# The triangular mask of the diagonal score tiles, written into PSUM by ScalarE instead of added by a matmul

**Profiler page.** The page is one execution under the profiler, slowest core; times in us unless marked ns, Lnnn a source line. Parts: engine busy times, 40 slices in busy tenths (PEclk is TensorE's granted clock), DMA queues, the critical chain, the costliest instruction groups (busy, mean ns, idle before and its releaser), DMA issues.

```text
span 1257.4 us, 22193 instructions
## 1 busy us (share of the span) xinstructions
PE 1107.9 (88%) x7590; PEld 607.5 (48%) x7590; DVE 974.0 (77%) x2573; ACT 643.3 (51%) x1249; POOL 691.9 (55%) x615
## 2 busy tenths in 40 slices
PE   5787886789999999999999999999999999999842
PEld 3554554344555545454555454545455545555421
DVE  5997995556878787878787878888888878787542
ACT  4777885245455554545544545454545454545410
POOL 4676775023555565656555564656565655555653
PEclk8998998689999999999999999999999999999965
DMA  6323341657373746364646565655546374643000
GB/s 192 126 85 116 95 109 21 97 78 103 55 105 61 97 61 94 61 94 60 95 72 89 75 91 76 94 73 82 84 72 94 61 108 62 95 65 48 11 9 8
DMA packets 74528, 99.74 MB, mean 79 GB/s; under 512 B 8240, under 2 KB 35280, under 8 KB 74416
## 3 DMA queue, kind: packets, MB, share of 16 engines
q1 hardware_dynamic: 74416, 98.32, 47.8%
HBM read 21.36 MB, written 4.19 MB: 20 GB/s over the span
## 4 chain that ended last, share of the span: by engine, by line
PE 53%; DVE 23%; DMA 10%; POOL 5%; issue 5%; ACT 2%; SPq 1%; POOLq 0%; DVEq 0%; ACTq 0%
PE b_p L1226 10%; PE b_out L1263 9%; PE b_p L1243 7%; PE b_sum L1276 6%; DVE b_p L945 6%; DMA QS_low<-mrow 5%; DMA QS_high<-q 4%; PE b_tail L1364 3%; PE b_p L1246 3%; PE b_hp L613 2%; PE b_tail L1214 2%; PE b_p L1231 2%; DVE e L368 2%; DVE fx L1027 2%; DVE s_row_max L950 2%
## 5 line engine op out<-in xcount | busy, mean ns | idle before, releaser
L945 DVE CUSTOM_DVE_ANT_0 b_p<-b_p,causal 128x512 f32<-128x512 f32 (+1 forms) x512 | 316.7, 634 | 122.1 <-PE b_p L1226 121.9
L899 POOL TENSOR_TENSOR s_prob<-s_prob,s_prob_j 128x512 f32<-128x512 f32 x192 | 254.5, 1348 | 211.1 <-PE b_out L1263 205.9
L1204 ACT ACTIVATE s_prob_j<-b_p 128x512 f32<-128x512 f32 x384 | 219.8, 595 | 164.7 <-PE b_p L1243 110.5
L1204 ACT ACTIVATE s_prob<-b_p 128x512 f32<-128x512 f32 x256 | 152.5, 597 | 242.7 <-PE b_p L1243 144.2
L1226 PE MATMUL b_p<-KS,QS_low 96*128 96x256 f32 (+3 forms) x512 | 175.7, 401 | 21.8 <-DVE s_row_max L945 17.6
L1226 PE MATMUL b_p<-KS,QS_high 96*128 96x256 f32 (+3 forms) x512 | 157.4, 364 | 0.8
L950 DVE TENSOR_REDUCE s_row_max<-b_p 128x2 f32<-128x512 f32 (+1 forms) x192 | 132.0, 687 | 33.6 <-PE b_p L1231 32.7
L1226 PEld LDWEIGHTS b_p<-KS,QS_low 96*128 96x128 f32 x512 | 89.9, 196 | 134.3 <-DVE s_row_max L945 52.2
L1243 PE MATMUL b_p<-QS_low,KS 98*128 98x512 f32 x320 | 141.0, 441 | 10.5 <-DMA QS_low<-mrow 10.5
L1243 PE MATMUL b_p<-QS_high,KS 98*128 98x512 f32 x320 | 142.2, 446 | 1.9 <-ACT s_prob_j L1204 1.4
L1226 PEld LDWEIGHTS b_p<-KS,QS_high 96*128 96x128 f32 x512 | 88.3, 190 | 81.1 <-DVE s_row_max L950 26.8
(11 more groups left out here) (170 smaller groups left out, 2082.9 us busy)
## 6 DMA issues: line engine op xcount, KB each, us to landing
QS_low<-q SPq DMA_DIRECT2D x96, 256.0 KB, 5.6
QS_high<-q SPq DMA_DIRECT2D x96, 256.0 KB, 6.7
adj<-in_adj SPq DMA_DIRECT2D x16, 1024.0 KB, 5.4
KS<-s SPq DMA_DIRECT2D x48, 256.0 KB, 5.6
live<-live SPq DMA_DIRECT2D x64, 128.0 KB, 8.6
x_all<-in_x SPq DMA_DIRECT2D x16, 256.0 KB, 5.7
out<-fo SPq DMA_DIRECT2D x16, 256.0 KB, 5.2
QS_low<-mrow SPq DMA_DIRECT2D x32, 16.0 KB
```

What stands on the lines that cost most here:

```text
L899: nc.gpsimd.tensor_tensor(to, to, prob_j[:, v - T], ALU.add).then_inc(S["added"], 1)
L945: nc.vector.tensor_tensor_reduce(out=src, in0=src, in1=k["causal"][:, N - width:N], scale=1.0, scalar=-3e38, op0=ALU.add, op1=ALU.max, acc ...
L1204: nc.scalar.activation(prob(h, v).rearrange("p e q -> p (e q)"), b_p2[:, v % 2], ACT.Exp, scale=SCALE).then_inc(S["p2_exp"], 1)
```

**Starting point.**

| what | value |
|---|---|
| median of 3 runs | 1259.56 us (1258.79 to 1263.16) |
| the profiled execution's own time | 1259.14 us |
| its span in the profile | 1257.4 us |
| TensorE matmul busy | 1107.9 us (88%), 7590 instructions |
| VectorE busy | 974.0 us (77%) |
| ScalarE busy | 643.3 us (51%) |
| GpSimd busy | 691.9 us (55%) |
| stretch 600 to 1000 us, busy of 400 us | TensorE 380.88, VectorE 332.12, ScalarE 202.11, GpSimd 230.73 us |
| granted TensorE clock, 600 to 1000 us | 1.00 |

**Task.**

```python
q = jnp.einsum('bnsd,neod->bneso', sx, wq)
k = jnp.einsum('bnsd,nod->bnso', sx, wk)
v = jnp.einsum('bnsd,nod->bnso', sx, wv)
causal = jnp.where(jnp.tril(jnp.ones((s, s), bool)), 0.0, -jnp.inf).astype(x.dtype)
scores = jnp.einsum('bnesd,bntd->bnest', q, k) * d ** 0.5 + causal
att = jax.nn.softmax(scores, axis=-1)
qkv = jnp.einsum('bnest,bntd->bnesd', att, v)
```

**Modification.** ScalarE copies the mask, four times side by side, into a pass 2 bank as soon as the bank's exponential is done, whenever the next unit of that bank is a diagonal one. That unit's score matmul then waits for the copy and accumulates onto it (`start=False`), and the mask matmul is left out. The very first diagonal unit of the kernel keeps the mask matmul.

```diff
@@ act
+            def seed(h, v):
+
+                following = h.g * UNITS2 + v + 2
+                g, w = following // UNITS2, following % UNITS2
+                j, i = unit_pass2(w)
+                if i == j and g < B * NH:
+                    act.wait_ge(S["p2_exp"], following - 1)
+                    nc.scalar.activation(b_p2[:, w % 2].rearrange("p (e q) -> p e q", e=NE), bcast(k["causalT"][:], 1, NE),
+                                         ACT.Copy).then_inc(S["seeded"], 1)
...
                             nc.scalar.activation(prob(h, v).rearrange("p e q -> p (e q)"), b_p2[:, v % 2], ACT.Exp,
                                                  scale=SCALE).then_inc(S["p2_exp"], 1)
+                            seed(h, v)
                         between(bt, n, u)
@@ pe, scores_pass2
-                wait(pe, S["p2_exp"], h.g * UNITS2 + v - 1)
+                seeded = i == j and h.g * UNITS2 + v > 0
+                if seeded:
+                    pe.wait_ge(S["seeded"], h.g * T + j)
+                else:
+                    wait(pe, S["p2_exp"], h.g * UNITS2 + v - 1)
                 if v == 0:
                     pe.wait_ge(qm_in[h.n], (h.bt.num + 1) * 16)
                 ins = nc.tensor.matmul(bank, KS[:, h.bt.par, h.n, P * j:P * j + P], QS[h.n // 2][:, h.n % 2, :, P * i:P * i + P],
-                                       start=True, stop=(i > j), skip_group_check=True)
-                if i == j:
+                                       start=not seeded, stop=(seeded or i > j), skip_group_check=True)
+                if i == j and not seeded:
                     ins = nc.tensor.matmul(bank, k["ident_bf"][:], bcast(k["causalT"][:], 1, NE),
                                            start=False, stop=True, skip_group_check=True)
                 ins.then_inc(S["p2"], 1)
```

More of the change, by code:

```diff
@@ L786, in phase_ffn @@
     S = {n: sem("f_" + n) for n in (
-        "p1", "p1_reduced", "p2", "p2_exp", "values", "added", "sums", "OT", "mT", "mrow", "minus_max",
+        "p1", "p1_reduced", "p2", "p2_exp", "seeded", "values", "added", "sums", "OT", "mT", "mrow", "minus_max",
         "live01",
```

**Effect.** The kernel now needs 5.8% more time.

The changed kernel takes 1332.54 us (median of 4 runs, 1331.12 to 1334.50), the kernel before 1259.17 us beside it: a ratio of 1.0582, with a 95% interval of 1.0549 to 1.0614. The change costs about 73 us. The profiled execution of after has a span of 1330.2 us.

A forecast was written before the change was run, and what follows sets the result against it. TensorE was taken to set the second stage's pace, VectorE close behind. About 0.5 us a head gained less 0.3 us lost, net 0.15 to 0.2 us, gave about 11 us over 64 heads: 1249 us, range 1226 to 1276 us.

The forecast's parts named there:

- units 0 and 4: Second stage, diagonal units where ScalarE has more room: they keep the saving of their mask matmuls, about 0.5 us a head.
- units 7 and 9: Second stage, diagonal units in ScalarE's crowded stretch: a wait of about 0.3 us for the copy eats the 0.23 us saved.
- ScalarE's copy of the queries: Second stage: comes 0.8 us later behind mask copies, VectorE's subtraction 0.45 us late, partly covered; loss 0.3 us a head.
- The gross gain: Removing 256 mask matmuls from the second stage: their line's 3% of the chain, some 38 us or 0.6 us a head.
- its sum by units: Second stage, per head: 0.23 us saved per mask matmul, less what late copies cost; net 0.15 to 0.2 us.
- The other side: Late query copy holds VectorE 0.8 us in every head, against 0.5 us gained: 1279 us; chance of slower 0.27.

**Why the prediction was wrong.**

**The main cause.** The change costs 73 us mainly because GpSimd's adds, which the diff doesn't touch, get in front of two short VectorE instructions that TensorE waits for. Of a head's four diagonal units, unit 4 comes right ahead of the value matmuls whose end lets GpSimd begin its three adds on the exponentials. Without its mask matmul the values come about half a microsecond earlier against VectorE, and in 27 of 64 heads the first add starts 0.03 to 0.14 us before VectorE negates the row maxima, instead of 0.1 to 0.4 us after. Both parts of the negation then last 1.2 to 1.3 us instead of 0.17, no matmul runs for 1.6 us or more, and behind that TensorE's granted clock falls to 0.50. With one wait that keeps the add behind the negation the changed kernel took 1267.95 us instead of 1332.54: 64.6 us of the 73 us lost. With the mask and the copies both left out, the same wait was worth 72.5 us (1300.43 to 1227.92), and without the wait this kernel, which only does less, was 40 us slower than the kernel before.

**The step that failed.** The prediction took units 0 and 4 as pure gain: they "have more room and keep theirs". It looked at what the copies of these units delay and not at what the missing matmul brings forward. For the earlier value matmuls, and for GpSimd's adds behind them, its sum had nothing and gave no reason; holding the order of add and negation, and changing nothing else, took 64.6 us off the changed kernel. With the mask matmul put back at units 0 and 4, and copies at 7 and 9 alone, the long parts of the negation fell from 55 to the 13 of the kernel before. That unit 4's saving did it, and not unit 0's, is read from the order of the trace and not shown by a run.

**The terms that the sum did have** were about right. For units 0 and 4 it had a gain of 0.46 us a head (0.23 us each), 29 us in all; with the order held, copies in place of mask matmuls there brought 23.8 us (1267.28 to 1243.48). It expected units 7 and 9 to lose what they save, and VectorE to lose 0.3 us a head, 19 us in all, because ScalarE's copy of the queries comes late behind the copies of the mask; with the order held, copies at 7 and 9 too cost 24.5 us (1243.48 to 1267.95). Together that is nothing gained in place of the forecast of about 11 us, an error of about 1% of the time; the rest of the miss is the collision. (Two of these kernels ran beside a kernel before that took 2.1 us more, so these differences are good to some 2 us.)

**The gross gain.** The prediction named two sizes for the mask matmuls: 38 us, from their line's 3% share of the chain, and 59 us, at 0.23 us each, with which its sum by units began. With the order held, taking the mask away altogether brought 39.4 us (1267.28 to 1227.92), and the four copies cost it again, 40.0 us (1227.92 to 1267.95). How much of the agreement with 38 us is luck is not known, since holding the first add doesn't hold all of VectorE clear of GpSimd: the once-a-batch instruction that writes `fx` took 1.64 us at the median in the kernel with masks and the wait, and 0.78 us in the one without masks.

**The other side** was named for the wrong reason. The sentence had 1279 us, from VectorE held by a late query copy in every head. VectorE's wait for it did grow, from 13.2 to 52.2 us, but with the order held 36.4 us of it were still there in a kernel of 1267.95 us.

**What stays open.** How the 64.6 us divide between the long negations themselves (57.9 us beyond their usual length, in which TensorE ran no matmul for 45.9 us, against 5.3 us before) and the low clock behind them was not separated by a run. Nor was it found why holding the add costs the kernel before 7 us, or why the kernel with copies at units 7 and 9 alone took 1287 us once and 1300 us three times.

**What to carry to other kernels.**

Ask of every instruction that is taken away what it was holding back: the work that follows it starts earlier, and an engine that the change doesn't touch may now get in front of a short instruction on the path. Where two instructions on VectorE and GpSimd start within half a microsecond of each other, and a run shows that their order matters, write the order into the kernel with a semaphore and don't leave it to timing. Measure the wait as well: it was worth 64.6 us in the changed kernel and cost 7 us in the kernel before. And work out a gain from one base only: the share of the chain gave 38 us for the mask matmuls, the single duration times its count 59 us, and 39.4 us were measured.

**What the runs showed of the hardware.**

A VectorE instruction on 128x16 elements, 0.17 us alone, took up to 1.28 us when a GpSimd add on SBUF had started 0.04 us ahead of it, and the next one waited for the next add in turn, so that two of GpSimd's three adds got in front of both. VectorE's row-max reductions out of PSUM showed nothing of this: in the trace of the changed kernel those of 512 elements took 702 ns in the mean with such an add beside them, and 695 ns without.

The granted clock fell to the lower level behind TensorE's standstills in the changed kernel: from 598 to 603 us TensorE was busy 3.00 of 5 us, with 1.62 us in which it waited for the negated maxima, and from 603 to 608 us the granted clock was 0.50. It also fell somewhat, to 0.97 from 600 to 1000 us, in the kernel with copies at units 7 and 9 alone, which has no such standstill. A ScalarE copy of 128x512 from bf16 in SBUF into PSUM took 602 ns, about as long as an exponential of that size out of PSUM (590 to 597 ns).
